# A graph network's first stage: eight of its 104 edge groups are summed from raw node rows fetched while the message table is built

## The chip, the core and the metric

The kernel runs on one core of a Trainium2 chip. The metric is the device time of one execution in microseconds (us). The profiler's page names the engines PE (TensorE), DVE (VectorE), ACT (ScalarE), POOL (GpSimd) and SP (SyncE, which here issues DMAs).

## What is computed

A graph with N = 12500 nodes of D = 128 features and E = 212500 edges, sorted by target, goes through two residual layers. The first, cut to what matters:

```python
h = relu(layernorm(x))
xW = einsum('nd,rde->nre', h, W_rel)          # R = 8 relations
agg = segment_sum(xW[src, edge_type], dst)
y = gelu(layernorm(agg + h @ W_self + b_conv) * g1 + b1)
h = h + y
x = x + h + gelu(layernorm(h) @ W1 + b1) @ W2 + b2
```

The second is a graph attention over the same edges with four heads: xt = relu(layernorm(x)) @ W, softmax over each target's edges, and the weighted sum of xt[src]. The output is x plus that sum.

## The kernel before

**Table stage.** 98 blocks of 128 nodes: ACT normalizes a block (`norm`), PE transposes it and multiplies it with the eight relation matrices, DVE and ACT evict the 128x1024 result (`evict_low`, `evict_high`), and SP stores it to `rel_table` in HBM, one row for each node and relation (`store_block`). SP then raises `tables_ready[0]`. POOL sets up constants and edge keys early in this stage and then waits for that semaphore.

**First stage.** The edges lie in 104 groups of 2048 (16 chunks of 128). For each group POOL issues 16 indirect DMAs, one for each chunk (`gather`, called by `first_gather`), which fetch the rows of `rel_table` into one of four slots of the tile `G`. PE multiplies each chunk with a one-hot of its targets and sums the 16 products in a bank (`add_edges`); DVE adds that sum to two blocks of `agg` (`add_sums` in `group_step`) and makes the one-hot of the group after next (`pick_group`, `pick_nodes`). A slot is free for POOL when PE's semaphore `agg_done` has counted the group that was in it; ACT copies the next group's indices (`next_indices`, `idx_ready`).

Eight groups behind (LAG = 2 times four slots) run the dense layers, four blocks (a "quad") for every four groups: 24 quads go along with the gathers. Each engine has its part written out in a fixed order: `quad_tensor`, `quad_vector`, `quad_scalar`, and `store_quad` on SP. For one quad on DVE: the first group's step, the self term's add (`self_add`) and first statistics (`quad_first`), the second group's step, the affine part (`quad_affine`), the third group's step, the residual and second statistics (`quad_second`), the fourth group's step, the third norm's statistics (`quad_third`), and the eviction of the next stage's table rows (`quad_out`). On PE: first group, self product, second and third group, `forward` (transposes, up- and down-projection), fourth group, `project`. The self rows of the next quad wait for the store of this quad's table rows (`s_xt`), since both lie in `w_all`.

**Second stage.** Attention over the same 104 groups, with gathers from `xt_table` (`att_gather`). The change doesn't touch it.

```python
for s in range(SLOTS):
    first_gather(i * SLOTS + s + SLOTS, s)     # waits: idx_ready, agg_done
```

Of the kernel before, what the change touches and what calls it, by code (L numbers as in the profile page):

```python
# [46 lines left out]
LAST = E - (GROUPS - 1) * GROUP  # L47
EVEN = (GROUPS - 1) // 16 * 16
# [100 lines left out]
def build(nc, x, src, dst, typ, W_rel, W_self, b_conv, g1, b1n, g2, b2n, W1, b1, W2, b2,  # L149
# [4 lines left out]
    x_mid = dram("x_mid", (P, BLOCKS, D))  # L154

    ctx = ExitStack()
    with ctx:
# [23 lines left out]
        x_res = sb("x_res", [P, BLOCKS + SPARE, D])  # L181
# [16 lines left out]
        here = sb("here", [1, 1], i32)  # L198

# [103 lines left out]
        rest_key = banks[7][:, 3 * D + 2 * CHUNKS:3 * D + 3 * CHUNKS]  # L303
        picks = [onehot[:, :, :], m_flat[:, 0:CHUNKS * P].rearrange("p (a b) -> p a b", b=P)]
# [15 lines left out]
        oh_ready, agg_done, c_group = (sem(n) for n in ("oh_ready", "agg_done", "c_group"))  # L320
        again_free, again_idx, again_gathered = sem("again_free"), sem("again_idx"), sem("again_gathered")
# [16 lines left out]
        fin_done, s_out, c_fin = sem("fin_done"), sem("s_out"), sem("c_fin")  # L338

# [49 lines left out]
        def _(sp):  # L389
# [4 lines left out]
            sp.dma_start(rows[:, 0, :], b_conv.rearrange("(o d) -> o d", o=1).to_broadcast([P, D])).then_inc(s_rows, 16)  # L394
            sp.wait_ge(s_edges_set, 3)
# [26 lines left out]
            def store_quad(n, lo):  # L422

                sp.wait_ge(mid_ready, n + 1)
                sp.dma_start(x_mid[:, bass.ds(lo, QUAD), :], X[:, :, :]).then_inc(s_mid, 16)
                sp.wait_ge(xt_sb, n + 1)
                sp.dma_start(xt_table.rearrange("(b p) k -> p b k", p=P)[:, bass.ds(lo, QUAD), :], xt_sbuf[:, :, :]).then_inc(s_xt, 16)

            store_quad(0, first_of(0))
            sp.wait_ge(s_mid, 16)  # L430
            sp.wait_ge(s_xt, 16)
            with sp.Fori(1, AHEAD) as n:
                store_quad(n, first_of(n))
# [35 lines left out]
        def _(pool):  # L469
# [44 lines left out]

            pool.wait_ge(tables_ready[0], 1)

            def first_gather(gr, s, first=False):
# [4 lines left out]
                gather(rel_table, s, D, gathered[0][s])  # L522
# [3 lines left out]
            with pool.Fori(0, (MAIN - SLOTS) // SLOTS) as i:  # L526
                for s in range(SLOTS):
                    first_gather(i * SLOTS + s + SLOTS, s)
            for gr in range((MAIN // SLOTS) * SLOTS, MAIN):
                first_gather(gr, gr % SLOTS)  # L530
# [42 lines left out]
        def _(act):  # L573
# [49 lines left out]
            def evict_high(b, j):  # L623
# [3 lines left out]
                norm(b + 2, s)  # L627
# [88 lines left out]
            def quad_scalar(n, lo, last, own):  # L716
# [10 lines left out]
                if not last:  # L727
                    idx_of(n, 1)
# [957 lines left out]
```

## Time and profile before

| | |
|---|---|
| median of 3 runs | 4515.54 us (4515.36 to 4516.65) |
| the profiled execution | 4515.14 us, its span 4513.4 us |
| PE, DVE busy | 2501.0 us (55%), 2473.1 us (55%) |
| ACT, POOL busy | 962.9 us (21%), 3200.7 us (71%) |
| mean granted clock of PE | 0.735 of full speed |
| DMA | 312.58 MB, mean 69 GB/s |

The table stage is the first 218 us, the first stage runs from there to about 2390, and the second stage takes the rest. Busy shares are means over stages with different limits, so they don't tell which engine a stage waits for; the chain of waits and a stretch of one stage do. A row in order of time gives start and length, and in brackets how long its engine was idle before it and what ended that.

### The profile page before, as it was taken

To read this page: it belongs to the slowest core of one execution; us is meant where nothing else is said; L and a number is where in the kernel's file an instruction comes from. 1 tells how busy PE (TensorE), PEld (TensorE's weight loads), DVE (VectorE), ACT (ScalarE), POOL (GpSimd) and SP (SyncE) were. 2 spreads that over 40 slices of the span, in tenths; PEclk is the share of its full clock that TensorE was granted. 3 is DMA by queue.
4 is the path that set the end of the run, shared out by engine and by line. 5 is a ranking of instruction groups with operands and counts; after the bars stand their busy time and mean duration, and the time that the engine had idled before them with its cause. 6 is when DMAs were issued, how large, how long until landed. Compare 5 with 4: busy or idle time off the path is not lost.

```text
span 4513.4 us, 54727 instructions
## 1 busy us (share of the span) xinstructions
PE 2501.0 (55%) x13901; PEld 2096.0 (46%) x13902; DVE 2473.1 (55%) x6772; ACT 962.9 (21%) x3200; POOL 3200.7 (71%) x3372
## 2 busy tenths in 40 slices
PE   7833444544444444444444666666666666666666
PEld 3422343433434334333333555555555555555555
DVE  6741333333333333333334777777777777777777
ACT  4500111111111111111122222222222222222222
POOL 1077777777777777777746777777777777777774
PEclk9966766666667666666666877787777777777777
DMA  8712222222222222222213222222222222222221
GB/s 279 273 49 53 58 62 57 62 57 59 59 57 62 57 59 60 57 62 57 60 42 108 55 56 59 57 57 59 57 59 57 57 59 57 59 57 57 59 57 45
DMA packets 170460, 312.58 MB, mean 69 GB/s; under 512 B 58980, under 2 KB 100108, under 8 KB 169615
## 3 DMA queue, kind: packets, MB, share of 16 engines
q0 software_dynamic: 107008, 222.77, 21.3%
q1 hardware_dynamic: 47810, 81.58, 5.2%
q10 hardware_dynamic: 15490, 6.87, 0.6%
q14 instruction: 139, 1.14, 0.1%
q8 instruction: 13, 0.21, 0.0%
HBM read 239.51 MB, written 71.49 MB: 69 GB/s over the span
## 4 chain that ended last, share of the span: by engine, by line
POOL 69%; issue 23%; PE 5%; DVE 2%; DMA 1%; POOLq 1%; ACT 0%; DVEq 0%; ACTq 0%; SPq 0%
POOL G L512 69%; PE bank L1440 1%; PE quad L1440 1%; PE quad L1441 1%; PE bank L1441 1%; PE quad L1511 0%; PE bank L1482 0%; DMA x_res<-in_x 0%; DMA rel_table<-G 0%; PE quad L1517 0%; ACT A L663 0%; PE quad L1434 0%; DVE onehot L1281 0%; DVE wide_rstd L816 0%; PE bank L1434 0%
## 5 line engine op out<-in xcount | busy, mean ns | idle before, releaser
L512 POOL DMA_INDIRECT G<-rel_table,idx x1680 | 1600.9, 953 | 704.4 <-issue 511.2
L512 POOL DMA_INDIRECT G<-xt_table,idx x1664 | 1579.0, 949 | 546.2 <-issue 546.2
L1602 PEld LDWEIGHTS quad<-ident,top 128*128 128x128 f32 x3328 | 566.8, 267 | 186.7 <-issue 183.7
L1025 DVE SCALAR_TENSOR_TENSOR agg<-bank,sel,agg 128x128 f32 x208 | 63.9, 348 | 1069.9 <-PE bank L1482 1068.3
L1602 PE MATMUL quad<-ident,top 128*128 128x128 f32 x3328 | 573.0, 352 | 117.4 <-DVEq L1238 117.2
L1633 PE MATMUL bank<-M,onehot 128*128 128x132 f32 x3328 | 445.1, 290 | 164.2 <-DVE M L1287 158.5
L1633 PEld LDWEIGHTS bank<-M,onehot 128*128 128x128 f32 x3328 | 411.0, 199 | 195.8 <-issue 195.8
L1482 PE MATMUL bank<-G,onehot 128*128 128x128 f32 x1664 | 274.1, 342 | 392.8 <-DMA G<-rel_table,idx 388.4
L1482 PEld LDWEIGHTS bank<-G,onehot 128*128 128x128 f32 x1664 | 270.2, 258 | 397.4 <-issue 397.4
L1618 PE MATMUL bank<-Z,w_all 128*128 128x8 f32 x832 | 162.4, 323 | 460.0 <-issue 454.0
L1618 PEld LDWEIGHTS bank<-Z,w_all 128*128 128x128 f32 x832 | 155.7, 280 | 477.2 <-issue 477.2
L1506 PE MATMUL quad<-ident,A 128*128 128x128 f32 x200 | 54.4, 428 | 564.1 <-ACT A L663 564.1
L768 ACT ACTIVATE M<-G,M 128x32 f32<-128x32 f32 x1664 | 363.8, 308 | 12.4
L1482 PE MATMUL bank<-G,M 128*128 128x128 f32 x1664 | 260.4, 330 | 123.0 <-DMA G<-rel_table,idx 121.0
L1482 PEld LDWEIGHTS bank<-G,M 128*128 128x128 f32 x1664 | 253.8, 245 | 129.6 <-issue 129.6
L1506 PEld LDWEIGHTS quad<-ident,A 128*128 128x128 f32 x200 | 35.8, 217 | 572.3 <-issue 572.3
L1251 DVE TENSOR_REDUCE tops<-quad 128x4 f32<-128x2048 f32 x104 | 238.3, 2291 | 28.7 <-DVE Z L1248 19.6
L1281 DVE TENSOR_TENSOR onehot<-iota,bank 128x2048 f32<-128x2048 f32 x104 | 237.9, 2287 | 5.3
L757 ACT ACTIVATE fade<-fade_arg 128x8 f32<-128x8 f32 x104 | 21.7, 209 | 979.4 <-DVEq L1262 970.8
L1287 DVE TENSOR_TENSOR M<-G,bank 128x640 f32<-128x640 f32 (+1 forms) x312 | 197.1, 683 | 18.5 <-DVE onehot L1281 18.5
L1597 PE MATMUL quad<-ident,w_all 128*128 128x512 bf16 x416 | 182.5, 589 | 17.8 <-DVEq L1227 17.8
L1511 PE MATMUL quad<-Y,w 128*128 128x512 f32 x200 | 147.4, 855 | 16.9 <-ACT Y L680 16.9
(320 smaller groups left out, 3449.5 us busy)
## 6 DMA issues: line engine op xcount, KB each, us to landing
rel_table<-G SPq DMA_DIRECT2D x98, 512.0 KB, 3.2
G<-rel_table,idx POOLq DMA_INDIRECT x1680, 2.6
G<-xt_table,idx POOLq DMA_INDIRECT x1664, 7.0
xt_table<-w_all SPq DMA_DIRECT2D x25, 264.0 KB, 3.2
x_mid<-X SPq DMA_DIRECT2D x25, 256.0 KB, 2.0
out<-A SPq DMA_DIRECT2D x24, 256.0 KB
x_res<-in_x ACTq DMA_DIRECT2D x12, 448.0 KB, 4.9
x_res<-x_mid SPq DMA_DIRECT2D x3, 1792.0 KB, 15.5
```

Of the source, the lines that this page charges most:

```text
L512: g.indirect_dma_start(out=G[:, s, c, 0:width], out_offset=None, in_=table, in_offset=bass.IndirectOffsetOnAxis(ap=idx[:, s, c:c + 1], axi ...
L768: ins = a.activation(M[:, c, hd, 0:HC], G[:, s, c, hd * HC:(hd + 1) * HC], ACT.Copy, scale=M[:, c, hd, HC:HD])
L1251: c.step(v.tensor_reduce(tops[:, :], quad[:, :].rearrange("p (j h e) -> p h j e", j=RUNS, h=HEADS), AX.XY, ALU.max))
L1281: v.tensor_tensor(onehot[:, :, :], iota1[:, :].rearrange("p (o e) -> p o e", o=1).to_broadcast([P, CHUNKS, P]), pick_key[:, k, :].rearrang ...
L1287: v.tensor_tensor(M[:, lo:hi, :, 0:HC], G[:, s, lo:hi, 0:D].rearrange("p c (h k) -> p c h k", h=HEADS), banks[7][:, lo * HEADS:hi * HEADS] ...
L1440: t.matmul(banks[2 + 3 * s][:, :], hT[:, s, :], w_all[:, 512:1024], start=True, stop=True).then_inc(xwB_ps, 1)
L1482: ins = t.matmul(banks[5 + k][:, 0:D], picks[k][:, c, :], G[:, s, c, 0:D], start=(c == 0), stop=(c == CHUNKS - 1))
L1511: t.matmul(banks[1 + c % 2][:, :], w1[:, c * P:(c + 1) * P], tT, start=True, stop=True).then_inc(up_ps, 1)
L1597: t.matmul(banks[j][:, :], miss[:, k, j, :], ident4[:, :, :].rearrange("p h e -> p (h e)"), start=True, stop=False)
L1602: ins = t.matmul(banks[j][:, hd * P:(hd + 1) * P], top[:, j, hd:hd + 1].to_broadcast([P, P]), ident[:, :], start=False, stop=(hd == HEADS ...
L1618: ins = t.matmul(banks[5][:, j * 2 * HEADS:(j + 1) * 2 * HEADS], hit[:, j, :], Z[:, 1:3, :].rearrange("p a h -> p (a h)"), start=True, sto ...
L1633: ins = t.matmul(banks[6][:, 0:XT], onehot[:, c, :], M[:, c, :, :].rearrange("p h k -> p (h k)"), start=(c == 0), stop=(c == CHUNKS - 1))
```

## The change

**Fetch.** Groups 15, 23, ... 71 (`EARLY_GROUPS`, every eighth group, the fourth group of each odd quad 1, 3, ... 15) are not gathered from `rel_table`. In the table stage POOL instead fetches the raw rows of `x` for their edges, 16 indirect DMAs a group, four at a time into five staging tiles (`fetch_rows`), and stores each piece of four chunks to a new tensor `early_rows` in HBM (`keep_rows`).

**Sum.** In the first stage SP loads a piece of raw rows (`load_rows`) into one of two buffers, DVE takes their statistics (`early_rows_stats`), and ACT normalizes them in place (`early_rows_scalar`). DVE makes one-hots of target and relation, two of 128x512 for each chunk (`early_hots`), and PE multiplies rows and one-hots into two banks (`early_products`), so that the raw rows are summed by target and relation. ACT copies the sums (`early_sum_scalar`), and PE multiplies them with the eight relation matrices, which SP has loaded again into the free slot (`load_weights`, `early_sums`); that counts `agg_done` for the group. Each quad of a pair carries two of the four pieces: one behind its second group, one behind `forward`. Banks of the up-projection and of `project` move, as two are taken.

**Order.** In the first 16 quads `quad_third` stands ahead of the fourth group's step on DVE; in odd quads that step stands behind `quad_out`. The loops over quads are written out.

The diff, cut to its core:

```diff
+EARLY = 8
+EARLY_STEP = 2 * SLOTS
+EARLY_FIRST = EARLY_STEP + SLOTS * LAG - 1
+EARLY_GROUPS = range(EARLY_FIRST, EARLY_FIRST + EARLY * EARLY_STEP, EARLY_STEP)
+PIECES = CHUNKS // QUAD
+STAGES = 5
...
+        early_flat = G[:, SLOTS - 1, :, :].rearrange("p c k -> p (c k)")
+        early_sum, w_rel = early_flat[:, 0:R * D], early_flat[:, R * D:2 * R * D]
+        stage = [early_raw[:, k, :, :] for k in range(2)] + [A[:, :, :], Y[:, :, :], X[:, :, :]]
+        hots = [s_flat[:, 0:4 * D].rearrange("p (r d) -> p r d", d=D), rows[:, :, :]]
+        cut = lambda lo, n: s_flat[:, 4 * D + lo:4 * D + lo + n]
+        early_key = cut(0, CHUNKS * R).rearrange("p (c r) -> p c r", r=R)
+        early_stats = cut(128, CHUNKS * 6).rearrange("p (c k) -> p c k", k=6)
+        early_mv = cut(224, CHUNKS * 2).rearrange("p (c k) -> p c k", k=2)
...
+            def load_rows(m, piece):
+                k = m * PIECES + piece
+                if k > 1:
+                    sp.wait_ge(hot_used, (k - 1) * 2 * QUAD)
+                sp.dma_start(early_raw[:, k % 2, :, :], early_rows[m, :, piece * QUAD:(piece + 1) * QUAD, :]).then_inc(rows_ready[k % 2], 16)
+            def load_weights(m):
+                sp.wait_ge(agg_done, EARLY_GROUPS[m] - SLOTS + 1)
+                sp.dma_start(w_rel.rearrange("p (r e) -> p r e", r=R), W_rel.rearrange("r d e -> d r e")).then_inc(w_back, 16)
...
+            def fetch_rows(i):
+                k = i % STAGES
+                if i >= STAGES:
+                    pool.wait_ge(stage_out[k], i // STAGES * 16)
+                for c in range(QUAD):
+                    g.indirect_dma_start(out=stage[k][:, c, :], out_offset=None, in_=x,
+                                         in_offset=bass.IndirectOffsetOnAxis(ap=early_idx[:, i // 4, i % 4 * QUAD + c:i % 4 * QUAD + c + 1], axis=0)).then_inc(stage_in[k], 16)
+            def keep_rows(i):
+                k = i % STAGES
+                pool.wait_ge(stage_in[k], (i // STAGES + 1) * 16 * QUAD)
+                g.dma_start(early_rows[i // 4, :, i % 4 * QUAD:i % 4 * QUAD + QUAD, :], stage[k]).then_inc(stage_out[k], 16)
+            for i in range(EARLY * 4):
+                fetch_rows(i)
+                if i:
+                    keep_rows(i - 1)
+            keep_rows(EARLY * 4 - 1)
...
+                if gr not in EARLY_GROUPS:
+                    gather(rel_table, s, D, gathered[0][s])
...
-                    a.activation(hid[:, c % 2, :], banks[1 + c % 2][:, :], ACT.Gelu, bias=b1col[:, c:c + 1]).then_inc(up_sb, 1)
+                    a.activation(hid[:, c % 2, :], banks[1 - c % 2][:, :], ACT.Gelu, bias=b1col[:, c:c + 1]).then_inc(up_sb, 1)
...
+            def early_rows_scalar(m, piece):
+                k = m * PIECES + piece
+                act.wait_ge(early_norm, k + 1)
+                for j in range(QUAD):
+                    c = piece * QUAD + j
+                    a.activation(early_raw[:, k % 2, j, :], early_raw[:, k % 2, j, :], ACT.Relu,
+                                 bias=early_shift[:, c:c + 1], scale=early_rstd[:, c:c + 1]).then_inc(early_ready, 1)
+            def early_sum_scalar(m):
+                act.wait_ge(hot_used, (m + 1) * 2 * CHUNKS)
+                for h in range(2):
+                    a.copy(early_sum[:, h * 4 * D:(h + 1) * 4 * D], banks[2 + 2 * h][:, :]).then_inc(early_sb, 1)
...
+                if more and g + 2 in EARLY_GROUPS:
+                    c.n += 1
+                    dve.sem_inc(c_group, 1)
...
+            def early_keys(m):
+                c = Chain(dve, c_keys, m * 2)
+                c.step(v.tensor_tensor(early_key, early_typ[:, m, :].rearrange("p (c o) -> p c o", o=1).to_broadcast([P, CHUNKS, R]),
+                                       iota[:, 0:R].rearrange("p (o r) -> p o r", o=1).to_broadcast([P, CHUNKS, R]), ALU.is_equal))
+                c.step(v.tensor_tensor(early_key, early_key, nkey_all[:, EARLY_GROUPS[m], :].rearrange("p (c o) -> p c o", o=1).to_broadcast([P, CHUNKS, R]), ALU.mult))
+            def early_rows_stats(m, piece):
+                k = m * PIECES + piece
+                of = slice(piece * QUAD, (piece + 1) * QUAD)
+                dve.wait_ge(rows_ready[k % 2], k // 2 * 16 + 16)
+                stats_steps(nc, Chain(dve, c_early, k * STATS_STEPS), dve_stop, [early_raw[:, k % 2, j, :] for j in range(QUAD)],
+                            early_stats[:, of, :], early_mv[:, of, :], early_var[:, of], early_tmp[:, of], early_rstd[:, of], early_shift[:, of])
+                dve.sem_inc(early_norm, 1)
+            def early_hots(m, piece):
+                for i in range(2 * QUAD * piece, 2 * QUAD * (piece + 1)):
+                    h = i % 2
+                    if i > 1:
+                        dve.wait_ge(hot_used, m * 2 * CHUNKS + i - 1)
+                    v.tensor_tensor(hots[h], iota1[:, :].rearrange("p (o e) -> p o e", o=1).to_broadcast([P, 4, P]),
+                                    early_key[:, i // 2, 4 * h:4 * h + 4].rearrange("p (r o) -> p r o", o=1).to_broadcast([P, 4, P]), ALU.is_equal).then_inc(hot_ready, 1)
...
+                m = early_of(n)
                 group_step(g, 0, True)
                 self_add(n, QUAD)
                 if last:
                     self_add(n + 1, BLOCKS - AHEAD * QUAD)
                 quad_first(n, first_of(n))
+                if n == 0:
+                    early_keys(0)
+                    early_rows_stats(0, 0)
                 group_step(g + 1, 1, not last)
+                if m is not None:
+                    early_hots(m, n % 2 * 2)
                 quad_affine(n)
                 group_step(g + 2, 0, not last)
                 quad_second(n, first_of(n))
+                if m is None and not last:
+                    group_step(g + 3, 1, True)
+                if m is not None and n % 2 == 0:
+                    early_rows_stats(m, 1)
+                    early_rows_stats(m, 2)
+                if m is not None and n % 2:
+                    early_rows_stats(m, 3)
+                    if m + 1 < EARLY:
+                        early_rows_stats(m + 1, 0)
                 if last:
                     add_listed()
-                else:
-                    group_step(g + 3, 1, True)
                 quad_third(n)
                 if last:
                     turn_tables()
+                if m is not None and n % 2 == 0:
+                    group_step(g + 3, 1, True)
+                    early_hots(m, 1)
+                if m is not None and n % 2:
+                    early_hots(m, 3)
                 quad_out(n, first_of(n))
-            quad_vector(0)
-            with dve.Fori(1, AHEAD - 1) as n:
+                if m is not None and n % 2:
+                    group_step(g + 3, 1, True)
+                    if m + 1 < EARLY:
+                        early_keys(m + 1)
...
+            def early_products(m, piece):
+                k = m * PIECES + piece
+                for c in range(QUAD * piece, QUAD * (piece + 1)):
+                    pe.wait_ge(early_ready, m * CHUNKS + c + 1)
+                    for h in range(2):
+                        pe.wait_ge(hot_ready, m * 2 * CHUNKS + 2 * c + h + 1)
+                        ins = t.matmul(banks[2 + 2 * h][:, :], early_raw[:, k % 2, c % QUAD, :], hots[h].rearrange("p r d -> p (r d)"), start=(c == 0), stop=(c == CHUNKS - 1))
+                        ins.then_inc(hot_used, 1)
+            def early_sums(m, k):
+                pe.wait_ge(oh_ready, EARLY_GROUPS[m] + 1)
+                pe.wait_ge(early_sb, m * 2 + 2)
+                pe.wait_ge(w_back, m * 16 + 16)
+                for q in range(R):
+                    ins = t.matmul(banks[5 + k][:, 0:D], early_sum[:, q * D:(q + 1) * D], w_rel[:, q * D:(q + 1) * D], start=(q == 0), stop=(q == R - 1))
+                ins.then_inc(agg_done, 1)
...
+                    if m is not None and s == 1:
+                        early_products(m, n % 2 * 2)
                 forward(n)
                 if isinstance(n, int) and n == AHEAD - 1:
                     add_listed()
-                else:
+                elif m is None or n % 2 == 0:
                     add_edges(g + SLOTS - 1, SLOTS - 1, 1, landed(SLOTS - 1))
+                if m is not None:
+                    early_products(m, 1 + n % 2 * 2)
                 project(n)
-            with pe.Fori(0, AHEAD - 1) as n:
+                if m is not None and n % 2:
+                    early_sums(m, 1)
```

What the program's order shows at two places. On POOL, between its last setup and the first gather from the table (L507 and L581 are the same line of the two kernels). Before:

```order
L505 AFFINE_SELECT ident<-ident 128x512
L507 AFFINE_SELECT later<-later 128x128
L512 DMA G<-rel_table,idx 128x128 [waits tables_ready0,idx_ready0]
L512 DMA G<-rel_table,idx 128x128 x15
L512 DMA G<-rel_table,idx 128x128 [waits idx_ready0]
```

Now:

```order
L581 AFFINE_SELECT later<-later 128x128
L597 DMA early_raw<-in_x,early_idx 128x128 [waits early_set]
L604 DMA early_rows<-early_raw 128x512 [waits stage_in0]
L597 DMA A<-in_x,early_idx 128x128 x4
L604 DMA early_rows<-early_raw 128x512 [waits stage_in1]
L597 DMA early_raw<-in_x,early_idx 128x128 [waits stage_out0]
L586 DMA G<-rel_table,idx 128x128 [waits tables_ready0,idx_ready0]
```

128 gathers from `in_x` (the input x) and 32 stores now stand ahead of the first gather from the table, each store behind the landing of its piece.

On PE, the end of an odd quad, from the last matmuls of `forward` to the next quad's self product (the first operand behind the arrow is the moving one; `quad<-ident,A` are transposes, `wx` is the projection). Before:

```order
L1517 MATMUL quad<-w,w_all 128x128 [waits up_sb]
L1482 MATMUL bank<-G,M 128x128 [waits oh_ready]
L1506 MATMUL quad<-ident,A 128x128 [waits norm3_done]
L1539 MATMUL bank<-wx,Y 128x136 [waits t_sb]
L1482 MATMUL bank<-G,onehot 128x128 [waits gathered0_0,oh_ready]
L1548 MATMUL quad<-ident,w_all 128x128 [waits self_rows]
```

Now:

```order
L1688 MATMUL quad<-w,w_all 128x128 [waits up_sb]
L1745 MATMUL quad<-agg,early_raw 128x512 [waits hot_ready,early_ready]
L1745 MATMUL bank<-rows,early_raw 128x512 [waits hot_ready]
L1677 MATMUL quad<-ident,A 128x128 [waits norm3_done]
L1710 MATMUL quad<-wx,Y 128x136 [waits t_sb]
L1754 MATMUL bank<-G 128x128 [waits w_back,early_sb,oh_ready]
L1653 MATMUL bank<-G,onehot 128x128 [waits gathered0_0,oh_ready]
L1721 MATMUL quad<-ident,w_all 128x128 [waits self_rows,xt_sb]
```

The two rows of L1745 stand there four times (a piece); each of them waits for a one-hot of DVE (`hot_ready`). The fourth group's 16 matmuls are gone from here, and eight matmuls with the relation matrices come behind the projection.

## Rows read from the trace of the kernel before

**Rows 1.** The page: the chain of waits, shares of the span by engine.
```profile
POOL 69%; issue 23%; PE 5%; DVE 2%; DMA 1%; POOLq 1%; ACT 0%; DVEq 0%; ACTq 0%; SPq 0%
```

**Rows 2.** The page, groups: line engine op, out<-in xcount | busy, mean ns | idle before.
```profile
L512 POOL DMA_INDIRECT G<-rel_table,idx x1680 | 1600.9, 953 | 704.4 <-issue 511.2
```

**Rows 3.** Stretches: start:end, length, busy us (count) per engine, PEclk, DMA share, GB/s.
```profile
45.00:160.00 115.00, 114.72 (x310) 50.71 (x310) 80.74 (x314) 66.46 (x128) 0.00 (x0) 0.99 0.91 322
160.00:218.00 58.00, 53.37 (x167) 25.80 (x165) 43.54 (x134) 29.68 (x60) 0.00 (x0) 0.99 0.65 263
1180.10:1260.30 80.20, 36.56 (x196) 31.49 (x196) 29.53 (x97) 13.79 (x32) 60.70 (x65) 0.67 0.23 59
```

**Rows 4.** POOL in order of time: start, us, line, operation, [idle before].
```profile
41.60 0.29 POOL L507 TENSOR_SCALAR_AFFINE_SELECT later<-later 128x128 f32<-128x128 f32 x1
218.33 1.17 POOL L512 DMA_INDIRECT G<-rel_table,idx  x1 [176.44 <-SPq L419]
219.80 0.94 POOL L512 DMA_INDIRECT G<-rel_table,idx  x1 [0.30 <-issue]
```

**Rows 5.** DMA issues: name, queue, operation, count, median us from issue to landing.
```profile
G<-rel_table,idx POOLq DMA_INDIRECT x1680, 2.6
G<-xt_table,idx POOLq DMA_INDIRECT x1664, 7.0
```

**Rows 6.** PE in order of time, one quad of the dense layers.
```profile
1188.07 3.78 PE L1511 MATMUL quad<-Y,w 128*128 128x512 f32 x4 [0.68 <-ACT Y L680]
...
1195.17 1.02 PE L1511 MATMUL quad<-Y,w 128*128 128x512 f32 x2
1196.03 2.10 PE L1517 MATMUL quad<-w,w_all 128*128 128x128 f32 x16
1197.97 3.74 PE L1482 MATMUL bank<-G,M 128*128 128x128 f32 x32
1212.32 1.09 PE L1506 MATMUL quad<-ident,A 128*128 128x128 f32 x4 [10.61 <-ACT A L663]
...
1215.15 1.11 PE L1539 MATMUL quad<-wx,Y 128*128 128x136 f32 x4
...
1224.06 1.92 PE L1553 MATMUL quad<-w_all 128*128 128x128 f32 x8 [0.77 <-ACT w_all L706]
1228.53 6.63 PE L1482 MATMUL bank<-G,M 128*128 128x128 f32 x32 [2.54 <-DMA G<-rel_table,idx]
1248.56 5.22 PE L1482 MATMUL bank<-G,onehot 128*128 128x128 f32 x32 [13.40 <-DMA G<-rel_table,idx]
```

**Rows 7.** DVE in order of time, the same stretch.
```profile
1201.97 0.61 DVE L1025 SCALAR_TENSOR_TENSOR agg<-bank,sel,agg 128x128 f32 x2 [17.64 <-PE bank L1482]
...
1205.16 0.68 DVE L1092 TENSOR_TENSOR X<-X,quad 128x512 f32<-128x512 f32 x1
...
1226.24 0.69 DVE L1122 TENSOR_TENSOR agg<-agg,quad 128x512 f32 x1 [2.28 <-PE quad L1553]
...
1231.41 0.16 DVE L146 SCALAR_TENSOR_TENSOR shift<-mv,rstd 128x4 f32<-128x4 f32 x1
...
1257.21 0.68 DVE L1082 TENSOR_TENSOR Y<-Y,A 128x512 f32<-128x512 f32 x1
1258.02 0.69 DVE L1083 TENSOR_TENSOR X<-x_res,Y 128x512 f32<-128x512 f32 x1
...
1263.54 0.23 DVE L146 SCALAR_TENSOR_TENSOR shift<-mv,rstd 128x4 f32<-128x4 f32 x1
```

**Rows 8.** ACT in order of time, the same stretch.
```profile
1184.52 1.65 ACT L663 ACTIVATE A<-Y,shift,rstd 128x128 f32<-128x128 f32 x4 [16.10 <-DVEq L1056]
...
1220.87 1.65 ACT L703 ACTIVATE w_all<-x_res,shift_all,rstd_all 128x128 f32 x4 [6.71 <-DMA xt_table<-w_all]
```

**Rows 9.** POOL in order of time, beside two of the DVE rows above.
```profile
1257.02 0.94 POOL L512 DMA_INDIRECT G<-rel_table,idx  x1 [0.30 <-issue]
1258.27 1.27 POOL L512 DMA_INDIRECT G<-rel_table,idx  x1 [0.30 <-issue]
```

More of the change, by code:

```diff
@@ L338, in build, with early_of, landed_of @@
         fin_done, s_out, c_fin = sem("fin_done"), sem("s_out"), sem("c_fin")
+        def early_of(n):
+            return n // 2 if n // 2 < EARLY else None
+        def landed_of(gr):
+            return 16 * CHUNKS * len([k for k in range(gr % SLOTS, gr + 1, SLOTS) if k not in EARLY_GROUPS])
         def turns_of(b):
@@ L521, in first_gather @@
                 pool_stop(pool)
-                gather(rel_table, s, D, gathered[0][s])
+                if gr not in EARLY_GROUPS:
+                    gather(rel_table, s, D, gathered[0][s])
             for s in range(SLOTS):
                 first_gather(s, s, True)
[L526 to L529, printed above, removed]
+            for gr in range(SLOTS, MAIN):
                 first_gather(gr, gr % SLOTS)
@@ L726, in quad_scalar @@
                 first_norm(n, lo)
+                if m == 0 and n == 0:
+                    early_rows_scalar(0, 0)
                 if not last:
@@ L738, in quad_scalar @@
                 third_norm(n)
-            quad_scalar(0, 0, False, True)
-            with act.Fori(1, AHEAD - 1) as n:
-                quad_scalar(n, first_of(n), False, True)
+                if m is not None and n % 2:
+                    early_sum_scalar(m)
+            for n in range(AHEAD - 1):
+                quad_scalar(n, first_of(n), False, True, early_of(n))
             quad_scalar(AHEAD - 1, first_of(AHEAD - 1), True, True)
@@ L1123, in self_add @@
                 dve.wait_ge(self_done, m + 1)
+            v.tensor_copy(early_typ[:, :, :], early_typ[:, :, :].bitcast(i32)).then_inc(early_typed, 1)
+            dve.wait_ge(early_typed, 1)
             dve.wait_ge(agg_set, ROUNDS)
-            with dve.Fori(0, LAG) as i:
-                for s in range(SLOTS):
-                    group_step(i * SLOTS + s, s % 2, True)
+            for gr in range(LAG * SLOTS):
+                group_step(gr, gr % 2, True)
             def add_listed():
@@ L1174, in quad_vector @@
                 g = n * SLOTS + LAG * SLOTS
-                last = isinstance(n, int) and n == AHEAD - 1
+                last = n == AHEAD - 1
+                m = early_of(n)
                 group_step(g, 0, True)
@@ L1578, in quad_tensor @@
                     add_listed()
-                else:
+                elif m is None or n % 2 == 0:
                     add_edges(g + SLOTS - 1, SLOTS - 1, 1, landed(SLOTS - 1))
+                if m is not None:
+                    early_products(m, 1 + n % 2 * 2)
                 project(n)
-            with pe.Fori(0, AHEAD - 1) as n:
+                if m is not None and n % 2:
+                    early_sums(m, 1)
+            for n in range(AHEAD):
                 quad_tensor(n)
-            quad_tensor(AHEAD - 1)
             n = load_redo_count(pe)
```

79 lines of the change are left out of this document (63 added, 16 removed).

## The prediction, made before the changed kernel was run

> **What bounds the kernel now.** I read the chain of waits first. GpSimd (POOL) holds 69% of the span and "issue", the pause between its gathers, 23% [rows 1]: the kernel is a string of gathers, one after another on POOL, in both stages. The reader sees the price of one in the groups and in order of time: 0.953 us busy and 0.30 us of pause [rows 2, 4], so 1.25 us, and 16 of them make a group of 2048 edges. The stretch of one quad in the steady first stage says the same: 80.2 us for four groups, of which POOL is busy 60.7, PE 36.6, DVE 29.5 and ACT 13.8 [rows 3]. So a group costs 20.05 us there, and dense work is free as long as its chain keeps up. Next, the table stage: POOL's last setup ends at 41.9 us and its first gather starts at 218.3, after 176.4 us of waiting for the table [rows 4]. In that time PE is busy 114.7 of 115 us and the DMA engines 91%, then 65% [rows 3]. That idle POOL time is what the change uses.
>
> Then I followed one quad in order of time, to see how much room its chain has. PE waits 13.4 us for the third group's gather and 2.5 us for the second [rows 6]; elsewhere one engine waits for another. So a quad's chain needs about 80.2 - 15.9 = 64 us of the 80.2 that its gathers take.
>
> **What the change takes away.** Eight groups are not gathered in the first stage: 128 x 1.25 = 160 us of POOL. A pair of quads has seven gathered groups, 140.4 us, where it had eight, 160.4.
>
> **What it adds in the table stage.** POOL issues 128 gathers of raw rows there, 128 x 1.247 = 159.6 us, and 32 stores. No row shows a store issued by POOL. Its bounds are the pause alone, 0.3 us, and a whole gather with a landing behind it, 1.25 + 2.6 us [rows 4, 5]; I take a gather's 1.25, since it is the same engine preparing 128 rows, so 40 us. POOL would be done at 41.9 + 159.6 + 40 = 241.5. The DMA engines have 173 - 0.91 x 115 - 0.65 x 58 = 31 us to spare from 45 to 218 [rows 3]. The gathers need up to 0.23 x 160 = 37 us of all engines, by the share in the first stage, and the stores 8.4 MB at 322/0.91 = 354 GB/s, 24 us. The surplus of 30 us falls on the table's own stores, so the table ends at about 248. Nothing else in the kernel waits for the end of the table but the first gather, and that moves from 218 to 248: **+30** (bounds: 0, if stores cost only the pause and the DMA engines absorb all; +87, below).
> The Trainium skill, "SBUF — State Buffer", section "A bandwidth-pool intuition that's wrong (but worth ruling out)", gives about 358 GB/s between HBM and one core. By that figure, an estimate, the 52.3 MB after 45 us and 16.8 MB more would end at 238, ten us sooner. The trace shows 322 GB/s with the DMA engines at 91%.
>
> **What it adds in the first stage.** Per skipped group: 32 one-hots of 512 columns on DVE, 32 matmuls of 128x512 on PE in four pieces of eight, 8 matmuls of 128x128, 16 row norms and two copies on ACT, four more statistics. Statistics run on DVE while PE is in the dense matmuls (10 us, DVE idle), row norms behind ACT's last activation there, and the loads are issued by SP (SyncE) a quad ahead: nothing for these, and if that cover goes, 5.3 us a statistic. The pieces aren't covered: DVE's next step of the quad stands behind the one-hots and PE's next matmul behind the products.
>
> One piece: a matmul of this size takes 1.89 us after a pause (two in 3.78) and 1.02 later in the same run [rows 6]; those are the two clock levels, 1.2 and 2.4 GHz. Two buffers hold the one-hots, so at full clock two products take 1.02 + 0.68 (a DVE operation of 512 columns [rows 7]) + about 0.4 of hand-overs: 1.05 each. Each piece follows a pause of PE, as the up-projection does, so I take two matmuls at the low clock: 2 x 1.89 + 6 x 1.05 = **10.1 us** (bounds 8.2 and 15.1, all high or all low).
>
> The chain of an even quad then, from its first piece's start to the next quad's [rows 6 to 8]:
> - piece 10.1, third group's sum 3.74, DVE's add and next one-hot 3.45 (1201.71 to 1205.16), second stage with statistics 6.56 (1257.21 to 1263.77), hand-over 0.2
> - norm, transposes, copy 3.55 (1184.52 to 1188.07), dense matmuls 10.06 (1188.07 to 1198.13), hand-over 0.25
> - third norm's DVE part 5.33 (the same steps as 1226.24 to 1231.57). It no longer stands behind the fourth group, 7.0 us earlier than before (1198.13 to 1205.16)
> - the fourth group's DVE step 3.2, first one-hot 0.9, piece 10.1
> - transposes to projection 3.94 (1212.32 to 1216.26), output, store, landing 4.61 (to 1220.87), self rows 5.37 (to 1226.24), add and statistics 5.33 (to 1231.57)
> - second group's step 0.8 (without its one-hot, which belongs to the skipped group), first one-hot 0.9
>
> Sum 78.4. The odd quad has no fourth group in the chain (-3.2) but the full second step (+2.4): 77.6. Together 156; behind a piece the transposes and the projection run at full clock, about 1 us less each time, so **154 us a pair**. That is less than 160.4 and more than POOL's 140.4: the chain becomes the bound, and POOL waits. Its wait stands where the slot of the skipped group is reused: the gather four groups after it can't be issued before PE's eight matmuls of that group have run. Saved: 8 x (160.4 - 154) = 51 us. POOL also runs ahead at first: from the third group's last gather in an odd quad to the end of those matmuls a landing of 2.6 us [rows 5] and the terms above give 53 us, and POOL has three groups, 60 us, to gather in that time, so 7 us are free at once; as POOL gains 9 us on the chain in each pair until the slots are used up, the lead is 7 to 24 us, and I take 15. **-66** in the stage.
>
> One more cost: the second of two DVE operations with both inputs in SBUF was in progress when a gather started, which took 1.27 us instead of 0.94 [rows 7, 9]. The 256 one-hots are such operations (their keys lie in SBUF; the older one-hots read PSUM). At 0.33 each that is at most 10.6 us a pair, POOL at 151: still below 154, so nothing.
> The Trainium skill, "SBUF — State Buffer", section "SBUF: two separate sides", says that such an operation takes a port pair shared with GpSimd for its whole length and the other engine blocks; by that rule the price would be up to the operation's rest each time. The row agrees: the gather at 1258.27 lost 0.33 us under an operation that ended at 1258.71.
>
> On SP's queue the loads of rows for the fourth piece stand ahead of the store of the output table and wait for the second piece; that store waits for the projection behind the same piece anyway: nothing. The two loads of indices at the start go ahead of the edge loads, which the table needs only in its last round: nothing, and if POOL's setup slipped by them, the same slip in the fetch. Unrolling the loops I cost at nothing: gathers run at the same pace in straight code (219.80) as in the loop (1257.02) [rows 4, 9].
>
> **Sum.** The profiled execution took 4515.1 us, 0.4 below the median of the runs. 4515 + 30 - 66 = **4479**.
>
> **The rivals.**
> - *POOL stays the bound.* If PE is still at the high clock when a piece starts, and hand-overs overlap, the chain is near 146, and a pair takes POOL's 140.4 plus half of the 10.6: 145.7. 8 x 14.7 = 118 off, 30 on: **4427**. For it: my sum adds hand-overs one by one. Against: PE's mean clock in the quad is only 0.67 [rows 3].
> - *The fetch outlasts the table* (slower). Each store of a piece waits until the piece has landed, and the next four gathers, 5 us, are all that lies between. At a landing of 2.6 us nothing waits; at 7.0 us, as in the second stage [rows 5], each of 32 stores waits 2 us, POOL ends at 305, and the first gather is 87 us late: 4515 + 87 - 66 = **4536**. It decides from a landing of 6.3 us on (+66). For it: the DMA engines are at 91% there.
> - *The clock doesn't rise in the pieces* (slower). At 15.1 us a piece a pair takes 174: 8 x 13.6 = 109 on, and 30: **4654**. From 11.2 us a piece (158.5 a pair) there is no gain, and at 160 the change does nothing in the first stage. Against: the dense matmuls are at the high clock within 7 us of their start (1188.07, 1195.17) [rows 6].
>
> **Chances.** Forecast 0.54, POOL as bound 0.16, late fetch 0.15, slow pieces 0.15. A measurement of this kernel tells 0.2% (9 us) from no change. Faster: 0.48 + 0.16 + 0.04 of the last two = 0.68; same: 0.05 + 0.06 = 0.11; slower: 0.01 + 0.20 = 0.21. The range goes from 4425 (a chain near POOL's pace) to 4545 (a landing of 7 us, or pieces of 11.5): a tenth is left out at each end.
>
> **What would show it.** The first gather from the table at about 248; pairs at 154 us; one POOL wait a pair, behind the eight matmuls, some 9 us long; pieces of 10 us; gathers of up to 1.6 us beside one-hots. I am wrong if POOL's wait is absent or stands elsewhere, if the first gather is after 280, or if a piece takes over 11 us.

## The result: 4440.8 us, and the profile after

The changed kernel took 4440.8 us, the median of 8 runs (4430.9 to 4445.4), beside 4516.0 us of the kernel before (4512.2 to 4517.8). The ratio is 0.9832, with a 95% interval from 0.9821 to 0.9842: 75 us off, where 36 were forecast. The profiled execution took 4440.36 us, its span 4438.4.

First, on the page of the changed kernel, the chain of waits by engine, and the group of the gathers from the table.

```profile
POOL 44%; issue 15%; PE 2%; DVE 2%; ACT 1%; POOLq 0%; DMA 0%; DVEq 0%; ACTq 0%; SPq 0%
...
L586 POOL DMA_INDIRECT G<-rel_table,idx x1552 | 1516.5, 977 | 527.0 <-issue 502.6
```

The shares add up to 64%, where they made 100% before [rows 1]: the chain could be followed back only to 1598 us, into the last pairs of quads with a skipped group. POOL issues 128 gathers fewer than before [rows 2], and one takes 977 ns instead of 953.

Then two of the stretches of [rows 3], and one pair of quads in the steady first stage (columns: start:end, length, busy us of PE, PEld, DVE, ACT, POOL, then PEclk, DMA share, GB/s).

```profile
45.00:160.00 115.00, 105.48 (x284) 45.48 (x282) 75.18 (x298) 60.97 (x118) 87.37 (x100) 1.00 1.03 379
160.00:218.00 58.00, 50.91 (x145) 23.77 (x144) 32.44 (x116) 26.25 (x52) 43.76 (x51) 0.91 0.90 333
...
1286.30:1436.50 150.20, 95.54 (x440) 62.68 (x440) 91.22 (x307) 34.33 (x83) 111.06 (x112) 0.82 0.26 67
```

In the first 115 us the DMA engines are now full, at 379 GB/s, and PE, which was busy all the time there, is pushed back by 9 us. The pair takes 150.2 us (160.4 before, 154 forecast), and POOL is busy 111.1 of them. With 112 pauses of 0.30 that makes 144.7; the remaining 5.4 us are one wait. POOL in order of time shows where, and how the fetch goes:

```profile
43.58 1.16 POOL L597 DMA_INDIRECT early_raw<-in_x,early_idx  x1 [0.18 <-issue]
...
225.89 0.94 POOL L597 DMA_INDIRECT early_raw<-in_x,early_idx  x1 [0.30 <-issue]
226.84 0.58 POOL L604 DMA_DIRECT2D early_rows<-early_raw  x1
229.81 0.57 POOL L604 DMA_DIRECT2D early_rows<-early_raw  x1 [2.39 <-DMA early_raw<-in_x,early_idx]
236.68 1.01 POOL L586 DMA_INDIRECT G<-rel_table,idx  x1 [6.30 <-SPq L453]
...
1347.52 1.33 POOL L586 DMA_INDIRECT G<-rel_table,idx  x1 [0.30 <-issue]
1354.18 0.94 POOL L586 DMA_INDIRECT G<-rel_table,idx  x1 [5.32 <-issue]
...
2311.80 0.94 POOL L586 DMA_INDIRECT G<-xt_table,idx  x1 [37.92 <-issue]
```

A store stands right behind a gather, without the pause of 0.30, and so adds 0.6 us. The fetch is done at 230.4, POOL then waits 6.3 us for the table, and the first gather from it starts at 236.68, 18.35 us later than in [rows 4]. The row at 1354.18 is the first gather of group 59, four groups after the skipped group 55: its slot is free when the eight matmuls of group 55 have run. Such a wait stands at groups 35, 43, ... 75, six times, 4.7 to 7.0 us long, and nowhere else until the end of the stage. The last row is the first gather of the second stage. Before, that was:

```profile
2386.66 0.95 POOL L512 DMA_INDIRECT G<-xt_table,idx  x1 [39.49 <-issue]
```

So the second stage starts 74.9 us sooner. As the first gather from the table starts 18.3 us later, the first stage is 93.2 us shorter.

PE in order of time shows the last two pieces of one skipped group, the transposes and the projection behind the second of them, the eight matmuls that free the slot, and the first product of the next quad and of the one after it (a product of rows and one-hots is one row of two records):

```profile
1298.49 1.10 PE L1745 MATMUL quad<-agg,early_raw 128*128 128x512 f32 x2 [2.99 <-DVE agg L1264]
...
1305.33 1.02 PE L1745 MATMUL bank<-rows,early_raw 128*128 128x512 f32 x2
1306.19 3.73 PE L1653 MATMUL bank<-G,onehot 128*128 128x128 f32 x32
...
1323.44 3.78 PE L1682 MATMUL quad<-Y,w 128*128 128x512 f32 x4 [0.68 <-ACT Y L776]
...
1338.96 2.05 PE L1745 MATMUL quad<-agg,early_raw 128*128 128x512 f32 x2 [6.12 <-DVE agg L1264]
1340.80 1.91 PE L1745 MATMUL bank<-rows,early_raw 128*128 128x512 f32 x2
1342.51 1.92 PE L1745 MATMUL quad<-agg,early_raw 128*128 128x512 f32 x2
1344.21 1.18 PE L1745 MATMUL bank<-rows,early_raw 128*128 128x512 f32 x2
...
1348.20 1.02 PE L1745 MATMUL bank<-rows,early_raw 128*128 128x512 f32 x2
1349.06 0.60 PE L1677 MATMUL quad<-ident,A 128*128 128x128 f32 x4
1350.33 1.19 PE L1710 MATMUL quad<-wx,Y 128*128 128x136 f32 x8 [0.67 <-ACT Y L776]
1351.37 2.02 PE L1754 MATMUL bank<-G 128*128 128x128 f32 x16
...
1371.28 2.05 PE L1745 MATMUL quad<-agg,early_raw 128*128 128x512 f32 x2 [7.19 <-DVE agg L1264]
...
1448.71 1.10 PE L1745 MATMUL quad<-agg,early_raw 128*128 128x512 f32 x2 [2.98 <-DVE agg L1264]
```

The piece at 1338.96 starts at the low clock, three products of 1.7 to 1.8 us and then five at 0.98, 10.1 us in all. The one at 1298.49, before which PE paused 3.0 us instead of 6.1, is at the high clock throughout: 7.7 us (1298.49 to 1306.19). Transposes and projection behind a piece take 2.46 us (1349.06 to 1351.52), not the 3.94 of [rows 6].

### The profile page after: what moved, and what is told of

The parts are those of the page before. It is cut to its first block, busy times and chain, and to the rows that moved or that the text cites. A ratio compares the mean times of both kernels' runs of the same rounds, so it can differ in the third digit from the quotient of the medians.

```text
span 4438.4 us, 53743 instructions
## 1 busy us (share of the span) xinstructions
PE 2709.9 (61%) x14285; PEld 2102.1 (47%) x14286; DVE 2741.2 (62%) x7733; ACT 1016.7 (23%) x3342; POOL 3256.1 (73%) x3404
## 4 chain that ended last, share of the span: by engine, by line
POOL 44%; issue 15%; PE 2%; DVE 2%; ACT 1%; POOLq 0%; DMA 0%; DVEq 0%; ACTq 0%; SPq 0%
POOL G L586 44%; PE bank L1653 1%; PE quad L1682 0%; PE quad L1688 0%; ACT A L759 0%; PE quad L1677 0%; PE quad L1710 0%; DVE stats L145 0%; DMA xt_table<-w_all 0%; DMA G<-rel_table,idx 0%; DVE var L131 0%; DVE rstd L133 0%; DVE var L132 0%; DVE onehot L1452 0%; PE quad L1745 0%
## 5 line engine op out<-in xcount | busy, mean ns | idle before, releaser
L586 POOL DMA_INDIRECT G<-rel_table,idx x1552 | 1516.5, 977 | 527.0 <-issue 502.6
L1800 PEld LDWEIGHTS quad<-ident,top 128*128 128x128 f32 x3328 | 576.3, 273 | 227.3 <-issue 227.1
L1800 PE MATMUL quad<-ident,top 128*128 128x128 f32 x3328 | 592.0, 360 | 142.0 <-DVEq L1409 141.5
L1653 PE MATMUL bank<-G,onehot 128*128 128x128 f32 x1664 | 224.6, 300 | 158.2 <-DMA G<-rel_table,idx 153.8
L1653 PEld LDWEIGHTS bank<-G,onehot 128*128 128x128 f32 x1664 | 221.1, 217 | 168.4 <-issue 168.4
L1745 PE MATMUL quad<-agg,early_raw 128*128 128x512 f32 x256 | 178.0, 784 | 180.7 <-DVE agg L1264 179.9
L1653 PE MATMUL bank<-G,M 128*128 128x128 f32 x1408 | 203.4, 314 | 84.0 <-DMA G<-rel_table,idx 82.2
L1653 PEld LDWEIGHTS bank<-G,M 128*128 128x128 f32 x1408 | 199.5, 230 | 86.7 <-issue 86.7
```

Source lines behind the costliest of these rows:

```text
L586: g.indirect_dma_start(out=G[:, s, c, 0:width], out_offset=None, in_=table, in_offset=bass.IndirectOffsetOnAxis(ap=idx[:, s, c:c + 1], axi ...
L1653: ins = t.matmul(banks[5 + k][:, 0:D], picks[k][:, c, :], G[:, s, c, 0:D], start=(c == 0), stop=(c == CHUNKS - 1))
L1745: ins = t.matmul(banks[2 + 2 * h][:, :], early_raw[:, k % 2, c % QUAD, :], hots[h].rearrange("p r d -> p (r d)"), start=(c == 0), stop=(c ...
L1800: ins = t.matmul(banks[j][:, hd * P:(hd + 1) * P], top[:, j, hd:hd + 1].to_broadcast([P, P]), ident[:, :], start=False, stop=(hd == HEADS ...
```

## The experiments

The question that the result leaves: where do 39 us more than forecast come from, and is the chain of the dense layers what sets 150.2 us a pair? The rival is POOL itself, whose gathers lose time beside the one-hots. Each kernel ran beside the kernel before, whose median was 4513.5 to 4516.1 us in these rounds; times are medians, and a difference between kernels of two rounds is only good to 2 or 3 us.

**The fetch alone.** The quads of the first stage are made to run without early sums, and every group is gathered:

```diff
         def early_of(n):
-            return n // 2 if n // 2 < EARLY else None
+            return None
...
-                if gr not in EARLY_GROUPS:
-                    gather(rel_table, s, D, gathered[0][s])
+                gather(rel_table, s, D, gathered[0][s])
```

> The rows are fetched and kept in the table stage as in the change, but all 104 groups are gathered and summed as before, and the loops stay written out. If the DMA engines set the end of the table: first gather from the table at 236 to 237 us, as in the changed kernel, 18 us late, and then 160.4 us a pair: 4516 + 18 = 4534. If the prediction's terms of the fetch hold: 30 us late, 4546. If part of the first stage's gain came from the loops written out or from the fetch itself: pairs shorter than 160.4, and under 4528.

Measured: 4531.3 us (4530.2 to 4534.3), ratio 1.0035 (1.0021 to 1.0049). The first gather is at 236.5, 18.2 us late, and the pairs take 159.9 to 160.5 us, as before. So the table's term is 18 us here and not 30. It isn't the same in every execution: in the kernels below with the whole fetch and its stores the first gather starts between 231.6 us (project_first) and 237.3 (thin_pieces), 13 to 19 us late.

**The fetch without its stores.** As above, and in `keep_rows`:

```diff
-                g.dma_start(early_rows[i // 4, :, i % 4 * QUAD:i % 4 * QUAD + QUAD, :], stage[k]).then_inc(stage_out[k], 16)
+                pool.sem_inc(stage_out[k], 16)
```

> As fetch_only, without the 32 stores of the fetched rows to HBM (8.4 MB). If the bytes on the DMA engines set the delay: the stores were 24 us of engine time in the prediction, more than the delay of 18, so that 0 to 5 us are left: first gather at 218 to 223, 4516 to 4521. If it is the gathers of single rows (64 KB each, 128 of them) that hold up the table's stores: 10 to 18 us are left, 4526 to 4534. POOL ends its fetch near 43.5 + 128 x 1.25 = 204 us by either.

Measured: 4517.5 us (4512.8 to 4520.8). In the profiled execution, which at 4512.8 us is the shortest of the 11, the first gather is at 220.6, 2.3 us late; by medians the kernel lies 5 us above order_only below, which has no fetch. So the gathers cost 2 to 5 us, and the other 14 to 16 come from the 8.4 MB of stores, as bytes or as what they do to the queue of the table's own stores. Its first stretch of the table stage:

```profile
45.00:160.00 115.00, 112.69 (x307) 49.86 (x306) 80.74 (x308) 65.34 (x126) 82.71 (x88) 1.00 1.02 369
```

With the gathers alone the DMA engines are as full as in the changed kernel (a share of 1.02), and yet PE loses 2.0 us there and not 9. The share by itself doesn't tell what a transfer costs the stage.

**Order and loops alone.** No fetch, no early sums; the first 16 quads keep the third norm ahead of the fourth group:

```diff
-                if m is None and not last:
+                if n >= 2 * EARLY and not last:
                     group_step(g + 3, 1, True)
...
                 quad_third(n)
+                if n < 2 * EARLY:
+                    group_step(g + 3, 1, True)
```

> No fetch and no early sums: only the loops written out, the moved banks, and in the first 16 quads the third norm's statistics ahead of the fourth group's step on DVE. If the first stage was a string of gathers that waits for nothing else: 160.4 us a pair as before, 4516 (4511 to 4521). If the order or the written-out loops give part of the gain of 93 us: lower by that part.

Measured: 4512.2 us (4509.1 to 4513.8), ratio 0.9990 (0.9981 to 0.9999). The pairs take 160.4 us as before, and the last gather of the stage ends at 2347.6 (2347.2 before). The profiled executions differ by 2.4 us (4512.7 and 4515.1), and that lies behind the first stage; its cause stays open. The order alone gives nothing while POOL is the bound.

**Half of the fetch.** `EARLY = 4` in the first of these kernels:

```diff
-EARLY = 8
+EARLY = 4
```

> fetch_only with half of the fetch: four groups instead of eight, done at about 137 us, while the DMA engines were 91% busy before. If the delay of the table falls due only when the spare of the whole stage is used up (31 us of engines, as the prediction reckoned; half of the fetch needs 30): none, first gather at 218 to 221, 4512 to 4517. If the engines push PE back as soon as they are full: 8 to 12 us late, first gather at 227 to 230, 4521 to 4526. The loops are written out, which by order_only takes 4 us off 4516.

Measured: 4524.5 us, with a wide spread (4517.7 to 4529.8); against order_only 12 us for half of the fetch, and 19 for all of it. The time is that of the second case. The profiled execution is the shortest of the 11 (4517.7), and there the first gather, at 223.75, lies between the two cases: 5.4 us later than before, 5.8 later than in order_only. Its two stretches of the table stage, and POOL behind its last store, show how:

```profile
45.00:160.00 115.00, 107.85 (x289) 46.60 (x288) 76.91 (x302) 62.28 (x120) 68.20 (x78) 1.00 1.02 376
160.00:218.00 58.00, 57.42 (x179) 27.90 (x178) 41.67 (x137) 30.97 (x59) 0.00 (x0) 1.00 0.68 273
```
```profile
138.45 0.57 POOL L600 DMA_DIRECT2D early_rows<-early_raw  x1 [5.04 <-DMA early_raw<-in_x,early_idx]
223.75 1.01 POOL L582 DMA_INDIRECT G<-rel_table,idx  x1 [84.73 <-SPq L453]
```

PE loses 6.9 us up to 160 (114.7 busy before), all of it before the fetch ends at 139. That the engines have a third of their time to spare behind 160 doesn't give it back, since PE is busy for 57.4 of the remaining 58 us. A spare that comes later is no spare. Why the median is some 7 us longer than this execution stays open.

**Keys in PSUM.** The one-hots keep their work, but one of their two inputs moves out of SBUF; keys are made for half a group at a time, as 64 columns fit:

```diff
-        early_key = cut(0, CHUNKS * R).rearrange("p (c r) -> p c r", r=R)
+        early_key = banks[7][:, 3 * D + 3 * CHUNKS:3 * D + 3 * CHUNKS + CHUNKS // 2 * R].rearrange("p (c r) -> p c r", r=R)
...
+                if m is not None and n % 2 == 0:
+                    early_keys(m, 1)
```

> The changed kernel with the keys of the 256 one-hots in PSUM, half a group's at a time, so that these operations have one input in SBUF. If the chain of the dense layers and pieces sets 150.2 us a pair: gathers come back to 0.95 us (36 us in all), POOL's waits grow by as much, about 4 us a pair, pairs stay at 149 to 151, and only the first two pairs gain: 4433 to 4441. If the time that gathers lose under those operations sets the pair: 146 us, 8 x 4 = 32 off: 4409.

Measured: 4433.2 us (4429.7 to 4435.0); the steady pairs take 150.1 to 150.6, one 153.0. Its group of gathers, and POOL in order of time at a wait:

```profile
L586 POOL DMA_INDIRECT G<-rel_table,idx x1552 | 1481.6, 955 | 555.8 <-issue 530.7
```
```profile
1333.27 0.94 POOL L586 DMA_INDIRECT G<-rel_table,idx  x1 [0.30 <-issue]
1345.36 0.94 POOL L586 DMA_INDIRECT G<-rel_table,idx  x1 [11.15 <-issue]
```

The gathers came back from 977 to 955 ns, 35 us in all, and POOL's wait grew by nearly as much as they gave in a pair (5.5 us; from 5.3 us to between 9.8 and 10.0 in five of the pairs, 11.2 in this one). The pair did not move: the chain sets it. Only the first pairs, in which POOL had not caught up with the chain, became shorter (144.0, 142.9 and 145.3 us to 140.1, 140.4 and 141.2).

**The order of the third norm undone**, in even quads:

```diff
                     early_rows_stats(m, 2)
+                    group_step(g + 3, 1, True)
...
-                    group_step(g + 3, 1, True)
                     early_hots(m, 1)
```

> The changed kernel with one part undone: in even quads DVE does the fourth group's step ahead of the third norm's statistics again. If the chain sets 150.2 us a pair: the piece behind them starts when statistics that begin 3.2 us later have ended, 2.9 us later than now, once a pair: 153.1 a pair, 8 x 2.9 = 23 on 4441, 4464, and POOL still waits once a pair. If POOL sets the pair: the wait of 5.3 us takes it up, 4441.

Measured: 4460.5 us (4459.1 to 4461.9), 20 on; the steady pairs take 152.0 to 155.3 (153.3 in the mean), and POOL waits twice in each, 7.8 to 10.2 and 1.8 to 2.7 us long, where one wait had been expected. A step of 2.9 us put into the chain comes out in the pair.

**Thin pieces.** All but the first two one-hots and products of a group have 4 columns:

```diff
+                        width = 4 * D if c == 0 else 4
-                        ins = t.matmul(banks[2 + 2 * h][:, :], early_raw[:, k % 2, c % QUAD, :], hots[h].rearrange("p r d -> p (r d)"), start=(c == 0), stop=(c == CHUNKS - 1))
+                        ins = t.matmul(banks[2 + 2 * h][:, 0:width], early_raw[:, k % 2, c % QUAD, :], hots[h].rearrange("p r d -> p (r d)")[:, 0:width], start=(c == 0), stop=(c == CHUNKS - 1))
```

> The changed kernel with 30 of the 32 one-hots and products of each skipped group cut to 4 columns (so the sums of those eight groups are left out), every hand-over kept. If the chain with full pieces sets the pair: it falls to some 132, POOL's own 140.4 becomes the pair and POOL waits nowhere: 8 x 10 off the pairs, less what the first two had already, about 4375 (4368 to 4390). If pieces lie beside other work: 4441.

Measured: 4373.6 us (4370.7 to 4378.5), pairs of 140, no wait of POOL. This is the floor of seven gathered groups, and the pieces are what lifts the chain above it. The kernel leaves out what the gathers lose beside one-hots too, but that was 5.5 us a pair, and the pair fell by 10.

**The piece behind the projection.**

```diff
-                if m is not None:
-                    early_products(m, 1 + n % 2 * 2)
                 project(n)
+                if m is not None:
+                    early_products(m, 1 + n % 2 * 2)
```

DVE's one-hots go behind `quad_out` likewise, and SP's load of the fourth piece behind `store_xt`.

> The changed kernel with the second piece of each quad behind the projection on PE and behind the eviction on DVE, so that it lies in the wait for the table store, its landing and the self rows. If only the piece's place counts: it hides there for 4 to 5 us of its 10, pairs fall to POOL's 145, 4400. By the chain's rows: transposes and projection lose the high clock that the piece in front of them gave (3.9 us instead of 2.5), and the next group's sum and the self product come behind the piece: 1 to 2 us more a quad, 153 a pair, 4455 to 4470.

Measured: 4469.2 us (4464.3 to 4470.7), pairs of 153.6. PE, and ACT behind it, in an odd quad:

```profile
1348.28 1.09 PE L1675 MATMUL quad<-ident,A 128*128 128x128 f32 x4 [7.11 <-ACT A L758]
1350.04 2.18 PE L1708 MATMUL quad<-wx,Y 128*128 128x136 f32 x8 [0.68 <-ACT Y L775]
1354.63 2.04 PE L1743 MATMUL quad<-agg,early_raw 128*128 128x512 f32 x2 [2.40 <-DVE agg L1263]
```
```profile
1364.83 0.59 ACT L816 COPY G<-quad 128x512 f32<-128x512 f32 x1 [14.85 <-PE bank L1743]
...
1365.89 1.65 ACT L798 ACTIVATE w_all<-x_res,shift_all,rstd_all 128x128 f32<-128x128 f32 x4
```

Without a piece in front, transposes and projection run at the low clock: 4.09 us from 1348.28 to DVE's next operation at 1352.37, where the changed kernel takes 2.62 (1349.06 to 1351.68). And ACT, whose copies of the sums stand ahead of the self rows, is held up by the end of the piece, which I had not counted. Both speak for the chain and against a piece that hides.

**Two one-hots ahead.** Before each piece DVE has a step of its own, while both buffers are free:

```diff
+                if m is not None:
+                    early_hots(m, n % 2 * 2, 0, 2)
                 group_step(g + 1, 1, not last)
...
+                if m is not None:
+                    early_hots(m, 1 + n % 2 * 2, 0, 2)
                 quad_third(n)
```

> The changed kernel with the first two one-hots of each piece made earlier, ahead of the DVE step that stands before the piece, so that PE does two products beside that step. By the chain: a piece ends about 3.5 us sooner in front of the projection and 1 to 3 sooner behind the second group, 9 to 13 a pair, so the chain is near 140 and POOL's pace beside the one-hots, 145, is the pair: 8 x 5 = 40 off, 4400 (4395 to 4415), POOL's waits gone. If the pace of the one-hots on DVE or POOL itself sets the pair: 4436 to 4445.

Measured: 4415.2 us (4409.8 to 4417.2), ratio 0.9780 (0.9767 to 0.9793); the steady pairs take 144.8 to 146.0 and POOL waits nowhere, so the mechanism came as expected. I had put the gain at 40 and it is 26: the first three pairs (144.0, 142.9 and 145.3 us) already ran at this pace.

**Both together**, two one-hots ahead and keys in PSUM.

> Both together: the first two one-hots of each piece made ahead, and the keys in PSUM. If the pairs of 145.4 us in hots_ahead are POOL's 140.4 and what its gathers lose under one-hots, they fall to 141 to 142 (the chain, near 140, is then next): 8 x 4 = 32 off 4415, 4383 (4378 to 4395). If the chain is what holds 145: 4411 to 4418, and POOL waits at the gather four groups after the skipped one.

Measured: 4370.6 us (4367.6 to 4372.8), ratio 0.9676 (0.9663 to 0.9690), 70 us below the changed kernel and 145 below the one before: the fastest of these. One steady pair, first of hots_ahead, then of this kernel (columns as above):

```profile
1273.90:1419.30 145.40, 94.46 (x440) 62.80 (x440) 90.77 (x306) 34.53 (x82) 111.25 (x113) 0.82 0.24 68
```
```profile
1245.90:1386.00 140.10, 92.37 (x438) 60.91 (x436) 88.97 (x305) 32.42 (x78) 105.96 (x112) 0.83 0.25 72
```

POOL's busy time falls by 5.3 us, and with it the pair by 5.3. Here the time that gathers lose counts in full, where in keys_psum it went into a wait. I had put that at 4 us a pair and the chain next behind it, which made the expectation 12 us too high; the chain with one-hots ahead is no longer than 140.

## Why the prediction went wrong, step by step

The mechanism held in nearly every step; two terms of the sum were mis-sized, both on the dear side. Read from the profiled execution, the sum is 4515.1 + 18.3 - 93.2 = 4440.2, where the prediction had 30 and 66. Of the 39 us, the table's term has 12 and the pairs have 30; the lead gave 3 back.

- **The bound of before** was POOL, as said: order_only moves the dense work and the pairs stay at 160.4 us.
- **The fetch** moved the table's end by 18.3, not 30. A store on POOL adds 0.6 us and not a gather's 1.25, 21 us less over 32 stores, of which a later start and waits took 10 back: POOL was done at 230.4, not 241.5. But it isn't POOL that sets the end, as it waits for the table after that; the fetch's traffic on the DMA engines does, as the sum had it, and the failed step is the size of that surplus. I took their full rate as 354 GB/s, from 322 at a share of 0.91, and they moved 379. Against that, the surplus was reckoned with the spare of the whole stage, and fetch_half shows that what is lost while the engines are full doesn't come back. Gathers alone cost 2 to 5 us (37 less 31 in the sum), the stores 14 to 16 (24 in the sum). How far the better rate alone explains the rest was not separated.
- The Trainium skill, "HBM Reference", "Specifications (TRN2)", says that a core that streams alone goes well above its share of about 358 GB/s, the figure that the prediction had quoted, to about 425. The 379 GB/s lie between them, so the share was no limit here.
- **The pair** was put at 154 us and is 150.2; over eight pairs that is 30 of the 39 us. Term by term: the four pieces take 7.7, 10.1, 9.4 and 10.1, 37.3 together instead of 40.4; transposes and projection 2.46 instead of the 2.9 that the correction for the clock had left, twice; the dense matmuls with their hand-over 9.5 and 9.8 instead of 10.3. That is 5 us; DVE's smaller terms gave about 1 more, and its step at the second group's sum, in front of which it waits 1 us, took nearly 2 back. By quads, all of it lies in the odd one: 72.8 us (1298.49 to 1371.28), where the sum less its 1 us for the clock had 76.6. The even one takes the 77.4 that it had (1371.28 to 1448.71), but by terms that cancel: the dense work is cheaper there too, and the output's way to HBM (4.9 us instead of 4.6), the self rows (5.8 instead of 5.4) and DVE's step are dearer. The failed step here is the price of PE's work by its clock: one price for all pieces, where the one behind the odd quad's second group lost nothing to the low clock, 1.05 us a product at the high clock where 0.98 show, and dense terms taken from a quad whose granted clock was 0.67 [rows 3], where the new pair has 0.82.
- **The lead** was 15 and is 12 (93.2 less eight times 10.2).
- **POOL's wait** stands once a pair, four groups behind the skipped one, as predicted; it is 5.3 us instead of 9, and the 3.8 us by which the pair is shorter are that difference.
- **The gathers beside one-hots** lose 5.5 us a pair (111.06 us of POOL against 105.53 in keys_psum) of the 10.6 at most, and they cost nothing in the steady pairs, as predicted. The Trainium skill, "SBUF — State Buffer", "SBUF: two separate sides", has the engine that comes second wait there until the other's instruction has ended, when the DVE operation has two inputs in SBUF and the one on GpSimd reads SBUF too, as a gather does its indices; with one input moved to PSUM the mean gather takes 955 ns, where it took 953 before the change, as that rule asks.
- **The rivals.** "POOL stays the bound" gave 145.7 us a pair; that is the pace of hots_ahead (145.4), one step beyond this change. The time measured lies nearer to its 4427 than to the forecast's 4479; it is the wait in each pair, and the pair that keys_psum leaves at 150.2, that speak against it. "The fetch outlasts the table" failed on its landings: POOL waited 5.4 us for them in all, not 2 us for each of 32 stores. "The clock doesn't rise" failed, as it rises within the fourth product of a piece at the latest. That loops written out cost nothing is borne out by order_only.

## What to carry to other kernels

When work is put into PE's pauses, its clock can be up more often and its other terms get cheaper with it (0.67 before, 0.82 in the new pair); a sum of rows of the old order is then too dear. Two limits that lie close together hide each other: keys in PSUM alone gave 8 us and one-hots ahead alone 26, both together 70, so a cost that "is hidden" should be tried again once the cover is gone. A transfer moved beside a stage that keeps the DMA engines busy can cost time at once, whatever is free later, and their share alone doesn't say how much: at 1.02 to 1.03 PE lost 2.0 us with the gathers and 9.2 with the stores as well.

## What was not expected of the hardware

- The DMA engines moved 379 GB/s over 115 us on one core, at a share of 1.03, with gathers, stores and the table's stores mixed; the table's stores then took 5.9 us to land instead of 3.2.
- A direct store of 256 KB costs POOL 0.58 us and no pause ahead of it, less than an indirect gather of 64 KB (0.94 and 0.30).
- How PE's clock starts a piece is not told by the pause ahead alone: the piece behind a pause of 3.0 us ran at the high clock throughout, and one of keys_psum behind 3.2 us began at it and then fell for three products (rows of 1.5 to 1.9 us, beside 1.0 to 1.1 at the high clock).
- Half of the fetch cost 12 of the 19 us that all of it cost over order_only, by medians, in runs that spread over 12 us; its profiled execution shows 5.8 of them.
